# One completion signal per group of gathered chunks in a graph attention kernel

## The edit

Each of the four slots gets one semaphore per group of chunks in place of a single one. A gather signals the semaphore of its group. The wait for all 14 gathers at the start of the step is gone; `z_start` waits for the group's own gathers ahead of that group's products.

```diff
-        gathered = sems("gathered", UN)
+        gathered = [sems(f"gathered{k}_", len(GROUPS)) for k in range(UN)]
...
-                for c in range(CH):
-                    pool.indirect_dma_start(
-                        out=gx[:, j, c, :], out_offset=None, in_=xl_tab,
-                        in_offset=bass.IndirectOffsetOnAxis(ap=edg[:, j, 0, c:c + 1], axis=0),
-                    ).then_inc(gathered[j], 16)
+                for q, (c0, m) in enumerate(GROUPS):
+                    for c in range(c0, c0 + m):
+                        pool.indirect_dma_start(
+                            out=gx[:, j, c, :], out_offset=None, in_=xl_tab,
+                            in_offset=bass.IndirectOffsetOnAxis(ap=edg[:, j, 0, c:c + 1], axis=0),
+                        ).then_inc(gathered[j][q], 16)
...
-            def z_start(w, j, q):
+            def z_start(w, j, r, q):
...
+                pe.wait_ge(gathered[(j - 1) % UN][q], in_slot(r, j, 1, UN, 16 * n))
...
                     pe.wait_ge(ea_loaded[(j - 1) % 2], in_slot(r, j, 1, 2, 16))
-                    pe.wait_ge(gathered[(j - 1) % UN], in_slot(r, j, 1, UN, 16 * CH))
-                    z_start(w, j, 0)
+                    z_start(w, j, r, 0)
```

More of the change, by code:

```diff
@@ L543, in step @@
                 if a:
-                    z_start(w, j, 1)
+                    z_start(w, j, r, 1)
                     z_end(w, j, 1)
@@ L571, in step @@
                 if a:
-                    z_start(w, j, 2)
+                    z_start(w, j, r, 2)
                     z_end(w, j, 2)
@@ L581, in step @@
                 if a:
-                    z_start(w, j, 3)
+                    z_start(w, j, r, 3)
                     z_end(w, j, 3)
```

## The computation

```python
h = _layer_norm(x, ln1_w)
xl = (h @ lin_l_w.T + lin_l_b).reshape(n, h_heads, c)
xr = (h @ lin_r_w.T + lin_r_b).reshape(n, h_heads, c)
e = (edge_attr @ lin_edge_w.T).reshape(-1, h_heads, c)
z = jax.nn.leaky_relu(xl[src] + xr[dst] + e, NEG_SLOPE)
logits = jnp.einsum('ehc,hc->eh', z, att)
m = jax.lax.stop_gradient(jax.ops.segment_max(logits, dst, num_segments=n))
num = jnp.exp(logits - m[dst])
den = jax.ops.segment_sum(num, dst, num_segments=n)
alpha = num / den[dst]
attn_out = jax.ops.segment_sum(xl[src] * alpha[..., None], dst, num_segments=n).reshape(n, d) + attn_bias
x = x + attn_out
x = x + jax.nn.relu(_layer_norm(x, ln2_w) @ fc_w.T) @ proj_w.T
```

## Where the time went without the edit

| what | value |
|---|---|
| median time of 3 runs | 2177.6 us (2174.39 to 2177.92) |
| the profiled execution's own time | 2178.34 us |
| span of that execution's profile | 2176.6 us |
| TensorE matmul busy | 1948.1 us, 90% |
| VectorE busy | 1870.3 us, 86% |
| GpSimd busy | 1529.6 us, 70%; 1,568 gathers, 971 ns each |
| ScalarE busy | 1484.7 us, 68% |
| mean data rate | 115 GB/s |

### One profiled run, no edit

One profiled execution on the slowest core, in us unless ns is written; L12 is line 12 of the kernel. 1 busy time (PEld: TensorE's weight loads), 2 busy tenths in 40 slices (PEclk: granted clock), 3 DMA queues, 4 the chain that ended last, 5 costly groups with the idle time before them and its releaser, 6 DMA issues.

```text
span 2176.6 us, 65487 instructions
## 1 busy us (share of the span) xinstructions
PE 1948.1 (90%) x20917; PEld 1871.7 (86%) x20917; DVE 1870.3 (86%) x5702; ACT 1484.7 (68%) x3684; POOL 1529.6 (70%) x1583
## 2 busy tenths in 40 slices
PE   5648999999999999999999999999999999999996
PEld 4548989998899988999999989999998899988996
DVE  6638988898888989898889898998898888989895
ACT  2325777777777777777777777777777777777774
POOL 1067777777777777777777777777777777777760
PEclk8669999999999999999999999999999999999997
DMA  3433343333333334444343334333333333333430
GB/s 115 138 114 114 118 120 117 119 118 117 117 118 118 116 118 120 122 121 121 120 118 118 117 118 119 117 118 118 119 117 118 117 117 118 118 118 120 124 96 8
DMA packets 156133, 250.93 MB, mean 115 GB/s; under 512 B 51776, under 2 KB 116416, under 8 KB 156096
## 3 DMA queue, kind: packets, MB, share of 16 engines
q1 hardware_dynamic: 105920, 147.62, 22.1%
q0 software_dynamic: 50176, 102.86, 16.4%
HBM read 236.51 MB, written 13.83 MB: 115 GB/s over the span
## 4 chain that ended last, share of the span: by engine, by line
issue 34%; PE 33%; DVE 15%; ACT 14%; DMA 2%; SPq 1%; ACTq 1%; DVEq 0%; POOL 0%; POOLq 0%
PE pag L520 17%; ACT mt L711 5%; PE pmt L514 3%; PE pz L497 3%; DVE zl L845 3%; DVE zl L838 3%; PE pz L499 3%; ACT zr L649 2%; PE pz L506 2%; PE pch L607 2%; DMA px<-x_in 2%; PE pch L555 2%; ACT off L661 2%; DVE scan L865 1%; PE pnd L537 1%
## 5 line engine op out<-in xcount | busy, mean ns | idle before, releaser
L439 POOL DMA_INDIRECT gx<-xl_tab,edg x1568 | 1521.9, 971 | 583.6 <-issue 477.2
L497 PE MATMUL pz<-w_e,ea 128*128 128x128 f32 x3136 | 564.2, 279 | 16.0 <-issue 16.0
L699 ACT ACTIVATE m<-m 128x1792 f32<-128x1792 bf16 x112 | 393.2, 3511 | 141.2 <-PE pag L520 139.7
L497 PEld LDWEIGHTS pz<-w_e,ea 128*128 128x128 f32 x3136 | 452.7, 193 | 16.5 <-issue 16.4
L499 PE MATMUL pz<-gx,ident 128*128 128x128 f32 x2240 | 436.3, 277 | 0.0
L520 PE MATMUL pag<-msg,m 128*128 128x136 f32 x3136 | 388.7, 282 | 2.2 <-DVE msg L1012 2.2
L520 PEld LDWEIGHTS pag<-msg,m 128*128 128x128 f32 x3136 | 375.2, 192 | 2.4 <-DVE msg L1012 2.3
L838 DVE SCALAR_TENSOR_TENSOR zl<-pz,zr 128x512 f32<-128x512 f32 x336 | 198.5, 591 | 179.7 <-ACT zr L649 179.7
L499 PEld LDWEIGHTS pz<-gx,ident 128*128 128x128 f32 x2240 | 343.3, 194 | 0.0
L506 PE MATMUL pz<-xrw,mt 128*128 128x128 bf16 x4704 | 337.2, 220 | 0.0
L506 PEld LDWEIGHTS pz<-xrw,mt 128*128 128x128 bf16 x4704 | 302.7, 98 | 5.4
(11 more groups left out here) (152 smaller groups left out, 3177.0 us busy)
## 6 DMA issues: line engine op xcount, KB each, us to landing
ea<-ea_t_in SPq DMA_DIRECT2D x112, 896.0 KB, 4.7
gx<-xl_tab,edg POOLq DMA_INDIRECT x1568
xq<-x_in SPq DMA_DIRECT2D x112, 64.0 KB
xw<-x_in SPq DMA_DIRECT2D x112, 64.0 KB
out_rows<-ob SPq DMA_DIRECT2D x112, 64.0 KB
px<-x_in SPq DMA_DIRECT2D x33, 192.0 KB, 2.3
xl_tab<-pf SPq DMA_DIRECT2D x33, 192.0 KB, 1.9
drow<-dst_row_in SPq DMA_DIRECT2D x112, 56.0 KB
```

The lines of the kernel that those rows point to most:

```text
L439: pool.indirect_dma_start(out=gx[:, j, c, :], out_offset=None, in_=xl_tab, in_offset=bass.IndirectOffsetOnAxis(ap=edg[:, j, 0, c:c + 1], a ...
L497: pe.matmul(pz[:, q % 2, k], ea[:, (j - 1) % 2, (c0 + k) * P:(c0 + k + 1) * P], w_e[:], start=k == 0, stop=False)
L699: nc.scalar.activation(m32[:, i], m16[:, (j - 1) % UN].rearrange("p n c -> p c n")[:, 0:CH], ACT.Copy).then_inc(a_m32, 1)
```

## Expected

TensorE was taken to bound the steady part, not the gathers. Minus 11 us won in the first items, against 0 to 3 us for added waits, gave net about minus 9 to minus 10: 2168 us, range 2162.5 to 2178.

## Timing with the edit

The kernel needs nearly the same time, 0.49% less.

The changed kernel takes 2166.02 us (median, 2164.19 to 2166.71) against 2176.32 us of the kernel before, measured beside it: a ratio of 0.9951, 95% interval 0.9939 to 0.9964, 10.3 us less. The profiled execution took 2165.58 us, 12.8 us less than that of the kernel before (2178.34), which was 2 us above its kernel's median; distances read from the two traces are to be held against 12.8, not 10.3.

What follows compares the result with a forecast made beforehand.

Steps and rivals of the forecast that it cites:

- TensorE, at 17.87 us per item, bounds the steady part: Items 3 to 111: TensorE's first products move 17.87 us per item, the last gathers 17.80, so TensorE never catches GpSimd.
- the wait of the change matters in the first four items and nowhere else: Whole run: GpSimd paces itself slightly faster than TensorE, so gather waits count only early; what is won there stays.
- The size of the lead: By item 3: 7.5 us for six gathers plus 3.6 us until TensorE reaches group 1, 11.1 us.
- less 1 or 2: Large edge-feature loads delay single gathers by about 2 us, which may take 1 or 2 us back from the gain.
- The sum: Gain before the cost of added waits: 11.1 us by item 3, perhaps 1 or 2 us taken back; stated as minus 11.
- a set distance ahead of the item's last gather: Group 1, the tightest: its last gather is six gathers ahead of the item's last, 6 x 1.25 = 7.5 us.
- 3.6 us: Start of the step: TensorE reaches group 1 this long after group 0, counted as part of the 11.1 us.
- Item 0: First item: gains less, as edge features and one-hots are not ready much ahead of 125 us, against 134.15 before.
- The cost of three more waits: TensorE's stream, 336 more waits in all: 0 to 0.03 us per steady item, 0 to 3 us.
- The forecast's strongest way to a slower kernel: Added waits on TensorE do not hide: 0.15 us per item, 17 us, ending about 2184 us; slower by over 0.2%: 0.12.
- the forecast's remark that these loads delay single gathers by about 2 us: Gathers: large edge-feature loads delay single ones by about 2 us, which may take 1 or 2 us of the gain back.

## Afterwards

### Why the prediction was right, and which step of it missed

The main cause is shown. The gain is won in the first items, where TensorE had waited for an item's last gather while the rows of its first groups were already there: three waits, 16.0 us, and a lower clock behind them (0.50 for about 6 us after the third). With the change 7.5 us of waiting are left, and TensorE is 12.3 us ahead at the last item. The gain is kept because every later item, too, may start before its last gathers. Undoing the change in the first seven items alone took the time back to 2176.29 us; undoing it in the other 105 alone took it to 2176.54 us; with both parts it is 2166.02 us.

- **Where the time is set.** The forecast was that TensorE, at 17.87 us per item, bounds the steady part, and that a lead won in the first items is carried to the end. Right: the lead is 12.0 us at item 9 and 12.3 us at item 111, and the pace is 17.849 us before and 17.846 us after, with no wait for a gather in it. It holds about 1.15 us per item in which TensorE waits for ScalarE and VectorE.
- **The step that missed: "the wait of the change matters in the first four items and nowhere else".** It rested on a gather of the kernel before at 2107.95 us, taken for its last one. The last is at 2112.95 us, so GpSimd goes at 17.85 us per item and not at 17.80, the same pace as TensorE. It does not run ahead and leave room. With the change TensorE starts item 111 at 2108.24, 6.5 us before that item's last gather is issued. With the wait for whole items put back in the loop, the first such item waited 9.86 us and nothing was gained in the end. The wait per group is needed in the later items as well, though it gains only in the first.
- **The size of the lead, forecast at 11.1 us less 1 or 2.** Measured: 12.3 us of lead at the end between the two traces, whose times differ by 12.8, and 10.3 us between the medians. The sum came near from partly wrong terms, and that is luck. It left out the clock: the last wait of the kernel before, 2.43 us at item 3, stretched the step behind it to 20.3 us at a mean granted clock of 0.85, against 17.6 us at 1.00, so the lead grew to 14.9 us at item 4. And it took the moment at which group 1's rows land as fixed, a set distance ahead of the item's last gather. Waits for group 1 then brought the lead down to 12.0 by item 9. With groups 0 and 1 waited for together, which that sum prices at 3.6 us, the lead at item 111 was only 0.9 us smaller and the time 2167.7 us.
- **Item 0, forecast to start near 125 us in place of 134.15.** It started at 124.95, released by its edge features, as forecast.
- **The cost of three more waits, forecast at 0 to 0.03 us per item.** None shows in the pace (17.846 us per item against 17.849). With all four signals waited for at the start of the step and again per group, seven waits more than before, it was 0.014 us per item, and the kernel took 2179.36 us. The forecast's strongest way to a slower kernel, 0.15 us per item and 2184 us, did not come.
- **The time.** Forecast 2168 us, measured 2166.02 us; 9 to 10 us less forecast, 10.3 measured.

What stays open: why the time from the end of a gather's issue to TensorE's start varies between 1.7 and 4.2 us. In the traces of the two kernels each of the six waits that ended 3.3 us or more behind it had a load of edge features issued 0.7 to 3.2 us before that end; where the load was 3.7 us or more before, it was 1.7 and 2.4 us. The third wait of the kernel before is one of the six: the last gather of item 3 was in issue from 185.09 to 186.03 us, and TensorE started at 190.27. With whole items waited for in the first seven, the load came after that gather's issue (184.89 to 185.83), and TensorE started at 188.48 without a wait. SyncE's timeline, the kernel before and then that run:

```profile
185.31 0.33 SPq L384 DMA_DIRECT2D ea<-ea_t_in  x1
...
186.09 0.33 SPq L384 DMA_DIRECT2D ea<-ea_t_in  x1
```

This fits the forecast's remark that these loads delay single gathers by about 2 us, but no run took a load away.

### What to carry to other kernels

Where producer and consumer run at the same pace, as here, a coarse wait costs once, in the first items, and splitting it gains once; but the lead lasts only if every later item has the finer wait as well, so look at how far the producer is ahead in the last item, not only at whether the consumer ever waits. Read the last producer row from a listing that is complete. And count what a wait does to TensorE's clock: the step behind a short wait can lose as much as the wait (here 2.4 us of wait, and a step of 20.3 us in place of 17.6).

### What the runs showed of the hardware

A gather's issue on GpSimd is held up by VectorE instructions that read two tensors from SBUF. Almost all gathers take 0.94 us of issue and start 1.25 us apart, 14 of them 17.5 us. About once per item one takes longer, 112 over 1.0 us in the kernel before. GpSimd's timeline there, then VectorE's:

```profile
1015.13 1.32 POOL L439 DMA_INDIRECT gx<-xl_tab,edg  x1 [0.30 <-issue]
```

```profile
1014.95 0.69 DVE L838 SCALAR_TENSOR_TENSOR zl<-zl,zr 128x512 f32<-128x512 f32 x1
```

and in the changed kernel, where the mask build hit a gather of items 5 to 8:

```profile
205.91 1.62 POOL L440 DMA_INDIRECT gx<-xl_tab,edg  x1 [0.30 <-issue]
```

```profile
205.63 1.09 DVE L893 TENSOR_TENSOR m<-dl,node_no 128x1792 bf16<-128x1792 bf16 x1
```

Both gathers started inside the VectorE instruction and ended 0.81 us after its end (1015.64 to 1016.45, 206.72 to 207.53). That is a stop until the other is through, not a sharing. The Trainium skill, page "SBUF — State Buffer", section "SBUF: two separate sides", says that VectorE and GpSimd share one port pair as an exclusive lock, held for a whole instruction by whichever starts first, and names VectorE instructions with two SBUF inputs against a GpSimd operation that reads SBUF as one case. The trace agrees: the first VectorE instruction reads `zl` and `zr`, the second `dl` and `node_no`, all four in SBUF, and the gathers, which read their row numbers from `edg` in SBUF, stop for 0.38 and 0.68 us.

The same line of VectorE holds up nothing where one of its inputs lies in PSUM. In the kernel before, 214 gathers started inside `zl<-pz,zr` with over 0.2 us of it to go, and none took over 0.95 us; the 106 that started so inside `zl<-zl,zr` all took 1.12 us or more. GpSimd, then VectorE:

```profile
1020.50 0.94 POOL L439 DMA_INDIRECT gx<-xl_tab,edg  x1 [0.30 <-issue]
```

```profile
1020.27 0.67 DVE L838 SCALAR_TENSOR_TENSOR zl<-pz,zr 128x512 f32<-128x512 f32 x1
```

This also fits how the gathers come to TensorE's pace: 17.5 us of their own, and one stop per item, mostly at the same VectorE instruction (0.33 to 0.46 us, 0.38 on average), make 17.85. VectorE works in step with TensorE, so a stop at one of its instructions would hold the gathers in step too. That they would run ahead without the stop is argued from the traces and was not tried.
